# Four-part token and context loads, first roots on GpSimd, and the int8 weight sums inside the first attention, in a four-layer kernel on one core

## What was changed

Tokens and context are each loaded in four transfers of four tiles. The constants are split: 388 of 812 columns come with the first part, the others with the later loads. The weights, biases and gates of the first attention are issued by ScalarE. VectorE takes statistics of four tiles as they land; GpSimd takes each four tiles' roots with a power operation. The sum of the int8 weights, the scales and a small cast move into steps 3, 5 and 8 of the first attention's loop. The padded copy of the context and its 16 transfers are gone: TensorE transposes the loaded context directly, and products with it use 96 rows. Some clears are dropped, and a few semaphores are merged.

```diff
 def att_vector(dve, A):
     x_ready(dve, A.sub)
-    if A.L == 0:
-        qff_scales(dve)
-        dve.wait_ge(ctx_all_loaded, 16)
-    else:
+    if A.L:
...
             if A.L != 1:
+                if i.t % 4 == 0:
+                    dve.wait_ge(quad_rooted, i.t // 4 + 1)
                 norm_tile(dve, A.sub, i)
...
         if A.L == 0 and (i := at(0)) is not None:
+            if i.t == 3:
+                qff_sums(dve)
+            if i.t == 5:
+                qff_scales(dve)
+            if i.t == 8:
+                dve.tensor_copy(ident16[:, :], ident).then_inc(setup_done, 1)
+            if i.t % 4 == 0:
+                dve.wait_ge(ctx_loaded[i.t // 4], 16)
             dve.bn_stats(stats[:, 1, i.t, :], ctx_all[:, i.t, :]).then_inc(ctx_stats, 1)
...
 def att_tensor(pe, A):
...
+        if A.L == 0 and (i := at(0)) is not None and i.t == 4:
+            qff_sum_tensor(pe)
...
-            pe.transpose(p_in[:, P:2 * P], (ctx_norm if A.L == 1 else ctx_nat)[:, r, :], ident)
+            pe.transpose(p_in[0:CTX, P:2 * P], ctx_norm[:, r, 0:CTX] if A.L == 1 else ctx_all[:, i.t, :], ident)
...
+def qff_sums(dve):
+    dve.wait_ge(setup_pad, 1)
+    dve.wait_ge(q_loaded, 48)
+    dve.tensor_reduce(q_sum[:, 0:3], q_nat[:, :, :], AX.X, ALU.add, apply_absolute_value=True).then_inc(qw_step, 1)
...
+def setup_loads(act):
+    att_weights(load, 0)          # each load is act.dma_start(...)
+    load(gates[:, 0:4], row("g_xattn").broadcast_to([P, 4]))
+    load(gates[:, 4:8], row("g_ffn").broadcast_to([P, 4]))
...
 def setup_sync(sp):
-    sp.dma_start(x[:, :, :], ...)
-    sp.dma_start(const[:, :], a["const"])
-    sp.dma_start(ctx_all[:, :, :], ...)
-    ... gates, then weights(0) ...
+    for q in range(4):
+        some = slice(4 * q, 4 * q + 4)
+        sp.dma_start(x[:, some, :], x_d[:, some, :]).then_inc(rows_loaded[q], 16)
+        if q == 0:
+            sp.dma_start(const[:, 0:C_IOTA], a["const"][:, 0:C_IOTA]).then_inc(const_loaded, 16)
+        sp.dma_start(ctx_all[:, some, :], ctx_d[:, some, :]).then_inc(ctx_loaded[q], 16)
     ... the three feed-forward weights, as before ...
...
 def setup_norms(dve):
-    dve.wait_ge(x_loaded, 16)
-    all_stats(dve, x)
-    norm_roots(dve, 0)
+    for q in range(4):
+        dve.wait_ge(rows_loaded[q], 16)
+        for t in range(4 * q, 4 * q + 4):
+            ins = dve.bn_stats(stats[:, 0, t, :], x[:, t, :])
+        linked_ln(dve, ins)
+        aggregate(dve, q)
...
 def setup_pool(pool):
...
+    for q in range(4):
+        quad_roots(pool, q, q + 1)
```

More of the change, by code:

```diff
@@ L132, in build @@
         ln_col = sb("ln_col", [P, 4])
-        ctx_nat = sb("ctx_nat", [P, 2, P])
         ctx_norm = sb("ctx_norm", [P, 2, P])
@@ L264, in build @@
         setup_loaded, later_loaded = sem("setup_loaded"), sem("later_loaded")
-        x_loaded, ctx_all_loaded, q_loaded = sem("x_loaded"), sem("ctx_all_loaded"), sem("q_loaded")
+        q_loaded = sem("q_loaded")
         setup_zero = sem("setup_zero")
@@ L269, in build @@
         gates_done = sem("gates_done")
-        ctx_loaded = [sem("ctx_loaded0"), sem("ctx_loaded1")]
+        ctx_loaded = [sem(f"ctx_loaded{q}") for q in range(4)]
         ln_link = sem("ln_link")
@@ L296, in build @@
         logits_done, logits_copied = sem("logits_done"), sem("logits_copied")
-        route_link, route_asked, route_exp = sem("route_link"), sem("route_asked"), sem("route_exp")
+        route_asked, route_exp = sem("route_asked"), sem("route_exp")
         w_loaded = [sem("w_loaded0"), sem("w_loaded1")]
         w_turned, w_copied = sem("w_turned"), sem("w_copied")
-        w_part, w_turned2 = sem("w_part"), sem("w_turned2")
         units_up, units_silu, units_h = sem("units_up"), sem("units_silu"), sem("units_h")
@@ L314, in build @@
         quad_aggregated, quad_var_ready, quad_rooted = sem("quad_aggregated"), sem("quad_var_ready"), sem("quad_rooted")
-        half_cleared = sem("half_cleared")
         pair_normed, pair_turned, pair_copied = sem("pair_normed"), sem("pair_turned"), sem("pair_copied")
@@ L323, in build @@
         y_stored = [sem(f"y_stored{r}") for r in range(12)]
-        y_loaded = [sem(f"y_loaded{g}") for g in range(4)]
+        rows_loaded = [sem(f"rows_loaded{q}") for q in range(4)]
         added, combined = sem("added"), sem("combined")
@@ L331, in build @@
         expert_results = [dram(f"expert_results{L}", 4 * HALF * P + BLOCKS * P, DIM) for L in (2, 3)]
-        ctx_d = a["ctx_768"].rearrange("(t b) s d -> t (b s) d", b=2)
+        x_d = a["x"].rearrange("(t b) s d -> (b s) t d", b=2)
+        ctx_d = a["ctx_768"].rearrange("(t b) s d -> (b s) t d", b=2)
         out_d = out.rearrange("(t b) s d -> (b s) t d", b=2)
@@ L399, in free_again @@
                 eng.wait_ge(s, base + per * (tile.t - lag + 1))
[L401 to L407, removed]
         def att_pool(pool, A):
@@ L431, in body @@
                     if i.t in (3, 5):
-                        quad_roots(pool, (i.t + 1) // 2, (i.t + 3) // 2)
+                        quad_roots(pool, (i.t + 1) // 2, ROOTED["late"] + (i.t - 1) // 2)
                 step = route_step(at)
                 if step in (0, 4):
-                    quad_roots(pool, step // 4, 4 * BLOCK[A.L].n + step // 4 + 1)
+                    quad_roots(pool, step // 4, ROOTED["third" if A.L == 2 else "fourth"] + step // 4 + 1)
                 if step in (1, 2, 5, 6):
@@ L587, in tile_stats @@
             dve.bn_stats(stats[:, 0, i.t, :], x[:, i.t, :]).then_inc(x_stats, 1)
[L589 to L593, removed]
         def norm_roots(dve, first, last=None, done=None, tiles=range(TILES)):
@@ L643, in body @@
                         act.activation(inT[:, r, 0, :], p_in[:, 0:P], ACT.Identity, bias=ln_col[:, 1:2], scale=ln_col[:, 0:1])
-                        act.activation(inT[:, r, 1, :], p_in[:, P:2 * P], ACT.Identity, bias=ln_col[:, 3:4],
-                                       scale=ln_col[:, 2:3]).then_inc(in_copied, 1)
+                        act.activation(inT[0:CTX, r, 1, :], p_in[0:CTX, P:2 * P], ACT.Identity, bias=ln_col[0:CTX, 3:4],
+                                       scale=ln_col[0:CTX, 2:3]).then_inc(in_copied, 1)
                     else:
                         act.copy(inT[:, r, 0, :], p_in[:, 0:P])
-                        act.copy(ctxT[:, i.t, :], p_in[:, P:2 * P]).then_inc(in_copied, 1)
+                        act.copy(ctxT[0:CTX, i.t, :], p_in[0:CTX, P:2 * P]).then_inc(in_copied, 1)
                 if A.L == 1 and (i := at(6)) is not None:
@@ L727, in body @@
                         pe.wait_ge(xn_ready, xn_base[A.sub] + i.t + 1)
-                        pe.wait_ge(ctx_loaded[r], 16 * (i.half + 1))
+                        if i.t % 4 == 0:
+                            pe.wait_ge(ctx_loaded[i.t // 4], 16)
                     free_again(pe, in_copied, A.base, i, 1)
                     pe.transpose(p_in[:, 0:P], (xnn if A.L == 1 else xn)[:, r, :], ident)
-                    pe.transpose(p_in[:, P:2 * P], (ctx_norm if A.L == 1 else ctx_nat)[:, r, :], ident).then_inc(in_turned, 1)
+                    pe.transpose(p_in[0:CTX, P:2 * P], ctx_norm[:, r, 0:CTX] if A.L == 1 else ctx_all[:, i.t, :], ident).then_inc(in_turned, 1)
                 if A.L == 1 and (i := at(6)) is not None:
@@ L740, in body @@
                     pe.matmul(A.p_qk[:, 0:P], wq, inT[:, r, 0, :], start=True, stop=True)
-                    pe.matmul(A.p_qk[:, P:2 * P], wk_, inT[:, r, 1, :] if A.L == 1 else ctxT[:, i.t, :],
+                    pe.matmul(A.p_qk[:, P:2 * P], wk_[0:CTX, :], inT[0:CTX, r, 1, :] if A.L == 1 else ctxT[0:CTX, i.t, :],
                               start=True, stop=True).then_inc(qk_projected, 1)
@@ L749, in body @@
                     free_again(pe, v_copied, A.base, i, 1)
-                    pe.matmul(A.p_v[:, 0:P], inT[:, i.par, 1, :] if A.L == 1 else ctxT[:, i.t, :], wv,
+                    pe.matmul(A.p_v[:, 0:P], inT[0:CTX, i.par, 1, :] if A.L == 1 else ctxT[0:CTX, i.t, :], wv[0:CTX, :],
                               start=True, stop=True).then_inc(v_projected, 1)
@@ L784, in body @@
                     pe.matmul(A.p_qk[:, 0:P], wq, inT[:, i.par, 0, :], start=True, stop=True)
-                    pe.matmul(A.p_qk[:, P:2 * P], wk_, ctxT[:, i.t, :], start=True, stop=True).then_inc(qk_projected, 1)
+                    pe.matmul(A.p_qk[:, P:2 * P], wk_[0:CTX, :], ctxT[0:CTX, i.t, :], start=True, stop=True).then_inc(qk_projected, 1)
                     free_again(pe, v_copied, A.base, i, 1)
@@ L790, in body @@
                         for j in range(2):
-                            last = pe.matmul(A.p_v[LEN * j:LEN * j + LEN, P * b:P * b + P], ctxT[:, i.t, LEN * b:LEN * b + LEN],
-                                             even_odd[:, A.L - 2, j, :], start=True, stop=True)
+                            last = pe.matmul(A.p_v[LEN * j:LEN * j + LEN, P * b:P * b + P], ctxT[0:CTX, i.t, LEN * b:LEN * b + LEN],
```

(99 more changed lines are left out.)

## The computation

```python
x = x + tanh(g_xattn[0]) * xattn0(layernorm(x), ctx)      # one head, q/k/v with biases
x = x + tanh(g_ffn[0])   * ffn0(layernorm(x))             # weights and activations rounded
# ffn0: w -> clip(round(w / mean|w|), -1, 1) * mean|w|, for w_gate, w_up, w_down (512 x 128 each)
# then a second attention with layer norms, a mixture of 16 experts, two 16-head attentions
# and two mixtures of 8 experts
```

## Baseline

| | before |
|---|---|
| median of 3 runs | 750.53 us (747.59 to 752.0) |
| profiled execution, its own time | 751.27 us |
| its span in the profile | 749.5 us |
| first 20.20 us: busy PE, DVE, ACT, POOL | 1.35, 9.35, 1.49, 8.45 us |
| 20.20 to 57.80 us, the first attention: busy PE, DVE, ACT, POOL | 33.84, 30.88, 26.18, 15.77 us |
| 57.80 to 78.00 us: busy PE, DVE, ACT, POOL | 4.69, 17.55, 11.00, 5.00 us |

### One profiled run, no edit

How to read it: one execution, slowest core, us unless ns; L and a number is a source line. 1 busy time by engine, 2 the same in 40 slices (tenths; PEclk the granted TensorE clock), 3 DMA queues, 4 the chain that set the end, 5 groups by cost and what they waited for, 6 DMA issues and landing times.

```text
span 749.5 us, 18735 instructions
## 1 busy us (share of the span) xinstructions
PE 585.8 (78%) x5775; PEld 487.8 (65%) x5775; DVE 537.3 (72%) x2104; ACT 393.6 (53%) x1004; POOL 293.6 (39%) x345
## 2 busy tenths in 40 slices
PE   0881664997799999779997374997999868899980
PEld 0771223876599899647675264995666657899980
DVE  4798996787977777838888663786798875456671
ACT  0675782983244444246664153773766523767740
POOL 4802461000000000054660657666866435764442
PEclk9995685995799999959999567998999965999995
DMA  6127005000000000000000122453300022232423
GB/s 176 25 51 297 0 2 186 2 3 7 8 22 21 14 21 14 0 1 3 3 2 3 45 79 77 125 173 97 107 3 2 3 77 68 65 89 65 121 68 91
DMA packets 48112, 41.52 MB, mean 55 GB/s; under 512 B 12414, under 2 KB 42652, under 8 KB 47772
## 3 DMA queue, kind: packets, MB, share of 16 engines
q1 hardware_dynamic: 43420, 30.79, 14.2%
q0 software_dynamic: 4608, 9.68, 3.8%
HBM read 24.19 MB, written 16.24 MB: 54 GB/s over the span
## 4 chain that ended last, share of the span: by engine, by line
PE 57%; DVE 22%; issue 6%; POOL 5%; ACT 4%; DMA 3%; SPq 2%; DVEq 0%; POOLq 0%; ACTq 0%
PE ps L1763 11%; PE ps L1168 8%; PE ps L1773 5%; PE ps L768 4%; POOL expert_rows L1843 3%; PE ps L778 2%; PE ps L791 2%; PE ps L1187 2%; PE ps L1185 2%; PE ps L1186 2%; PE ps L816 2%; PE ps L784 2%; DVE hs_col L937 1%; DVE space L932 1%; PE ps L821 1%
## 5 line engine op out<-in xcount | busy, mean ns | idle before, releaser
L628 POOL TENSOR_SCALAR xn<-x,moments,rstd 128x128 f32<-128x128 f32 x32 | 25.4, 794 | 208.8 <-DVE rstd L619 207.1
L1763 PE MATMUL ps<-space,xT 128*128 128x128 f32 (+1 forms) x800 | 106.9, 283 | 0.0
L1763 PEld LDWEIGHTS ps<-space,xT 128*128 128x128 f32 (+1 forms) x800 | 99.1, 194 | 0.1
L1325 DVE SCALAR_TENSOR_TENSOR x<-ps,ew,x 128x128 f32<-128x128 f32 x272 | 76.4, 344 | 28.2 <-PE ps L1168 25.0
L1843 POOL DMA_INDIRECT expert_rows<-sent,slot x64 | 62.1, 970 | 63.8 <-DVE slot L1564 45.5
L1610 DVE TENSOR_TENSOR space<-sg,ps 128x256 f32<-128x256 f32 x120 | 41.4, 372 | 52.7 <-PE ps L1773 44.8
L1168 PE MATMUL ps<-w_dn,space 128*128 128x128 f32 x544 | 73.2, 282 | 4.8 <-DVE space L1341 4.8
L1168 PEld LDWEIGHTS ps<-w_dn,space 128*128 128x128 f32 x544 | 69.1, 193 | 10.6 <-DVE space L1341 5.8
L1856 POOL DMA_INDIRECT expert_results<-space,b_to x62 | 59.3, 957 | 42.1 <-DVE b_to L1605 28.1
L1220 ACT ACTIVATE space<-ps 128x512 f32<-128x512 f32 x64 | 38.2, 598 | 58.2 <-PE ps L1187 57.9
L1693 ACT COPY xT<-w_block 128x512 f32 (+1 forms) x80 | 55.9, 698 | 15.8 <-issue 11.8
(11 more groups left out here) (308 smaller groups left out, 1499.0 us busy)
## 6 DMA issues: line engine op xcount, KB each, us to landing
expert_rows<-w_block SPq DMA_DIRECT2D x2, 2700.0 KB, 11.5
space<-expert_rows SPq DMA_DIRECT2D x80, 67.5 KB
x_split<-expert_results SPq DMA_DIRECT2D x16, 256.0 KB, 3.8
w_block<-in_L_ffn_w_dram SPq DMA_DIRECT2D x2, 1024.0 KB, 6.7
space<-in_L_ffn_w_dram SPq DMA_DIRECT2D x32, 64.0 KB, 1.9
space<-in_L_ffn_W_dram SPq DMA_DIRECT2D x32, 64.0 KB, 2.1
space<-in_L_ffn_W_dram SPq DMA_DIRECT2D x8, 176.0 KB, 2.5
w_block<-in_L_ffn_w_dram SPq DMA_DIRECT2D x2, 512.0 KB, 8.6
```

Source lines behind the costliest of these rows:

```text
L1325: last = dve.scalar_tensor_tensor(x[:, t, :], ps[:, BANK_Y[g % 2], P * j:P * j + P], ew[:, t, bass.ds(n.n, 1)], x[:, t, :], ALU.mult, ALU.add)
L1763: last = pe.matmul(ps[0:size, bank[s % 2], P * c:P * c + P], b_w[:, s % 2, W * k + off:W * k + off + size], b_xT[:, s % 2, :], start=True, ...
```

## Timing with the edit

The edit cost 0.98% of the run time.

| | before | after |
|---|---|---|
| median, measured together (4 runs each) | 749.06 us (745.91 to 752.0) | 755.77 us (754.09 to 759.07) |
| ratio, with its 95% interval | | 1.0098 [1.0059, 1.0138] |
| profiled execution, its own time | 751.27 us | 754.09 us |
| its span in the profile | 749.5 us | 752.2 us |
| mean granted clock of TensorE | 0.865 | 0.860 |

The changed kernel is slower by 1%, some 6.7 us. The forecast start is there, though. In the timeline of the changed kernel VectorE normalises the first tile at 13.12 us; before, it was at 20.19 us.

The account below looks back on a forecast made before the run. It took the start before the first normalised tile (20.19 us) as bounding, its shift reaching the end: 7.3 us earlier minus 2.2 us lost gives 5.1 us, so 745.4 us, with 741.3 to 749.5 us 8 times in 10.

Parts of the forecast that it names:

- The start: Before the first attention: fourth token part lands near 11 us, first normalised tile at about 12.9 us, 7.3 us earlier.
- What the loop gives back: First attention's loop: sum, scale steps and cast add about 2.8 us of VectorE; 2.2 us taken as lost.
- The stretch behind the attention: Behind the first attention: VectorE's chain, said to stay as it is.
- The step that failed: In the attention: transposes of 96 columns and missing context transfers bring next to nothing, as no engine waits for them.
- The rival named in the prediction: Loads or context delay the start to 16 us, sum's weight wait stalls 6 us: about 753 us; slower had chance 0.06.

Follow-up runs that it names:

- the two parts together: The changed kernel, unchanged, measured once more, so early-start schedule and 96-row products at once, against the kernel before: 755.23 us, ratio 1.0061.

## Review

### Why the prediction was wrong

The main cause of the outcome is TensorE's granted clock in the third and fourth attention, 300 and more us behind the place that the change was meant for. The change let the key and value products read 96 rows of the context in place of 128 rows padded with zeros. With that edit alone, in those two attentions only, the kernel before took 759.61 us against its own 750.55 us (medians; the ratio of the runs is 1.0091, 1.0058 to 1.0124). With everything changed but the 128 rows kept, it took 744.57 us against 751.23 us (ratio 0.9933, 0.9904 to 0.9962).

- **The start.** Forecast: the first normalised tile at 12.9 us, since the fourth part of the tokens lands near 11 us. The trace has 13.12 us and the tokens at 11.56 us, so the start is 7.1 us earlier. This step held.
- **What the loop gives back.** Forecast: 2.2 us, for the sum, the scales and the cast. Measured: 5.5 us. The sum took 1.75 us, the scales 0.65 us and the cast 0.2 us, as forecast, but nothing was absorbed: VectorE's wait for the value product stayed (3.8 us before, 4.1 us after), and its idle time before the output step grew by 1.1 us. And a term was missing: GpSimd's clearing of 4.7 us had moved behind the roots, where it held up a normalisation, for 1.5 us in one trace and for 4.5 us in another. The diff showed the move; only its effect on VectorE wasn't asked for.
- **The stretch behind the attention.** Forecast: unchanged. It became 1.5 us shorter, since GpSimd's later clears left it.
- **So far** the forecast was 5.1 us of gain. At the feed-forward part the two traces of the changed kernel show 3.1 and 0.6 us, and that of the kernel with the 128 rows kept 4.0 us. That kernel gained 6.7 us by its medians and 5.0 us by its ratio. The gain was mis-sized in its terms, but not in its sign; that 5.0 us is so near 5.1 us is in part luck, since some of it arose in later stages.
- **The step that failed** is the sentence that 96-column transposes bring next to nothing as no engine waits for them. It judged the narrower forms by whether an engine waits for them. By duration they are indeed neutral (the value product takes 285 ns with 96 rows and 286 ns with 128, both at full clock). But the sentence spoke of the transposes alone and didn't ask what the key and value products with 96 rows do to the clock. At the fourth attention's start TensorE falls to half clock (1.2 GHz in place of 2.4) after the pause ahead of it. With 128 rows in the key and value products it stayed there for 6.8, 10.2 and 6.8 us in three traces. With 96 rows it was 20.5 us in each of four, though TensorE was about as busy. That stage took 72.2 to 73.4 us with full rows and 76.9 to 77.5 us without. The third attention took 71.6 to 74.5 us with full rows and 76.0 to 77.7 us without.
- **The rival named in the prediction**, a delayed start and a stall on the weights, didn't happen: the start came at 13.12 us, not 16 us, and the weights were there when the sum was due. Its price of about 753 us is also not a clean sum: 4.2 us gained and 6 us lost make 752.3 us, and with the 2.2 us given back 754.5 us. That the measured 755.8 us lies near it is a coincidence.

The Trainium skill, page "TensorE: Matmul & The Clock Gate", section "Part 1: The HAM clock gate (the "warmup" mystery)", says that the clock follows how busy TensorE has been recently. The falls after pauses agree with that: the one ahead of the fourth attention came where TensorE was busy for 1.49 of 3 us. The return doesn't follow busy time as the profile counts it: with 2.77 of 3 us busy the 96-row kernel stayed at half clock where the full-row one, with 2.64, got it back. The measurement decides: here the rows of the products counted too.

What stays open: why the rows of a product should count for the clock at all, whether their number matters below 128 (with 32 rows the half clock lasted as long as with 96 at one stage's start and 3.4 us longer at the other's), which of the key and value products is enough to delay the clock, and why the two parts together measure 4.7 us above the kernel before and not about -1 us. The clearing's collision covers a part of that, 2.5 us between two traces; its long form appeared in one of three traces, and how often it strikes isn't known. The intervals of the single ratios are 4 us and more wide, so a good part of that gap can be noise.

### What to carry to other kernels

Where TensorE comes out of a pause, don't trim its products below the full 128 rows just because the padding is zeros: here the trimmed form was no shorter at either clock (value product 286 and 285 ns at full clock, 435 ns both at half clock), and it kept the clock at half speed for 10 to 14 us longer at one stage's start and for 3 to 10 us longer at another's. Compare the granted clock stage by stage, also in stages that a change only touches in passing. When a clearing or another long GpSimd instruction changes its place in the order, look at which of VectorE's instructions it will now lie under.

### What the runs showed of the hardware

- Zeros count: products over 128 rows, 32 of them zero, brought the full clock back within 6.8 to 10.2 us at the fourth attention's start; the same products over the 96 filled rows took 20.5 us, at the same number of instructions in the stage and about the same busy time. At the third attention's start it was 13.7 to 20.5 us against 23.9 us.
- Fewer rows hardly shorten a product: 286, 285 and 280 ns for the value product with 128, 96 and 32 rows. The key product even grew with 32 rows, from 275 to 321 ns at full clock.
- One normalisation by VectorE, 0.35 us on its own, lasted 1.84 and 4.85 us under a 4.6 to 4.7 us clearing by GpSimd, while additions from two buffers ran beside that clearing at 0.28 us as long as no blocked instruction stood ahead of them. A normalisation that started 0.17 us ahead of the clearing was held in one trace of three and passed in 0.35 us in the two others.
